# Attention pass: residual addition fused with its row maximum, and the row statistics spread among the score maxima

## The chip, the cores and the metric

The kernel runs on one core of a Trainium2 chip, in one launch. The metric is the device time of that core in microseconds (us), as the median of several executions of the same program. Everything is fp32 at the borders, with bf16 and fp32r copies inside.

## The reference, cut to what matters

The program computes a decoder layer on `x` of 16 sequences by 256 tokens by 256 channels: a time and channel mix, a cross attention to 120 context rows with 16 heads of 16, and a quantised feed-forward layer. The change touches the end of the attention and what the feed-forward layer takes from it.

```python
x = x + _L0_xattn_ref(ctx_1024, _layernorm(x), mask, Wq, Wk, Wv, Wo)
x = x + _L0_ffn_ref(_layernorm(x), W_in, b_in, W_out, b_out)

def _L0_xattn_ref(src, tgt, attention_mask, Wq, Wk, Wv, Wo):
    ...
    attn = jax.nn.softmax(scores, axis=-1)
    out = jnp.einsum('bhts,bhsd->bhtd', attn, v)
    return out.transpose(0, 2, 1, 3).reshape(b, t, d) @ Wo.T

def quantize_a16(x):
    amax = jnp.clip(jnp.max(jnp.abs(x)), 1e-08, None)
    ...
```

The feed-forward layer needs, of each row of the new `x`, mean and variance (for the layer norm), and the largest magnitude of the whole normalised tensor (for `quantize_a16`). The kernel gets that magnitude from each row's maximum and minimum, which the attention pass collects as soon as a row is final.

## The kernel before, in words

`build` runs seven passes. The one changed is `attention_pass`. It works through 16 sequences, called batches here (`b`). Each batch has 256 tokens, that is two tiles of 128 rows (`TILES`), and eight score tiles (`SCORES`, numbered `n` or `p`), each of four heads by 128 rows.

TensorE's program (the function `step` under `block.tensor`) holds, for each `p` of 0 to 7, `scores(b + 2, p)` (L1361, four matmuls into one of two PSUM banks `a_ps_s`), then `logits(b, p)` (L1375, two matmuls into one of two banks `a_ps_p`). After `p` of 1 stand the transposition of the split maxima (L1409) and `weigh(b - 1, ...)` (L1391), after `p` of 5 `weigh(b, ...)`, and at the end of the step `output(b - 1)` (L1400), which writes the attention's result for one batch into the PSUM bank `a_ps_m`. I write s0 to s7 for the score groups, l0 to l7 for the logits, T for the transposition, W for a `weigh` and O for `output`.

VectorE's program holds, for each `n` of 0 to 7, `maxima(b + 2, n)` (L1279), which reduces one score bank to its row maxima `a_top` and so frees the bank: `scores` with number `n` waits on the semaphore `top` for maximum `n - 2`, since there are two banks. Between these maxima stand, by the hand-written order in `step`: after `n` of 1 the copy of the transposed maxima (`rows_of_maxima`, L1300) and `residual(b - 2)`; after `n` of 3 `normalise` (L1306, `a_heads`); and after `n` of 7 the four small instructions of `split` (L1288 to L1294, `top_parts`) and a second `normalise`.

`residual` adds `a_ps_m` to the batch's two tiles of `xs` in one instruction (L1311), increments the semaphore `x`, takes mean and variance of each tile (`bn_stats`, L1315), then the row maximum (L1316) and the row minimum (L1317) of both tiles. `output` of the next batch waits on `x`, since it writes the same bank `a_ps_m`.

ScalarE takes the exponentials (L1260) of the logits, eight per batch; logits `p` wait for exponential `p - 2`. Between them it forms the inverse sums (`sums_inverse`, L1252 and L1254), which `normalise` waits for. In the steps 14 and 15 there are no scores left, and so no maxima. After the loop VectorE runs `residual(14)`, `normalise(15, ...)` and `residual(15)`; the next pass begins with the statistics of all rows.

Of the kernel before, what the change touches and what calls it, by code (L numbers as in the profile page):

```python
# [12 lines left out]
ALU = mybir.AluOpType  # L13
ACT = mybir.ActivationFunctionType
AX = mybir.AxisListType
# [6 lines left out]
B, T, C = 16, 256, 256  # L22
# [12 lines left out]
NEG_HUGE = -1e38  # L35
# [7 lines left out]
def wait(eng, sem, g, per=1, k=0, back=0):  # L43

    if isinstance(g, int) and g < back:
        return
    eng.wait_ge(sem, (g - back) * per + (k + 1))  # L47


def within(g, count=G):  # L50

    return not isinstance(g, int) or 0 <= g < count
# [1117 lines left out]
TILES = T // P  # L1170
# [14 lines left out]
def attention_pass(nc, shared, dram):  # L1185

    with ExitStack() as stack:
        m = Memory(nc, stack, shared["whole"])
        xs, stats, values, x_max, x_min = (shared[n] for n in ("xs", "stats", "values", "x_max", "x_min"))
# [10 lines left out]
        ps_m, ps_top = m.ps("a_ps_m", [P, TILES, C]), m.ps("a_ps_top")  # L1200
        top_bank = ps_top[:].bitcast(BF16)
        s = {n: m.sem("a_" + n) for n in """top_in v_block
            scores top top_split top_tr top_t logits probs sums ln rsum heads wo x""".split()}
# [3 lines left out]
        def part_of_top(part):  # L1207
            return top_parts[:, :, part * H:(part + 1) * H]

        with nc.Block() as block:  # L1210
            @block.sync
            def _(sp):
                def load(b):

                    wait(sp, s["logits"], b, PAIRS, PAIRS - 1, back=SLOTTED)
                    load_rows(sp, dram, q_pack[b % SLOTTED], k_pack[b % SLOTTED], b, rows_in[b % SLOTTED])

                def maxima_rows(b):

                    wait(sp, s["top_t"], b)  # L1220
                    sp.dma_start(q_pack[b % SLOTTED][Q_ROWS:Q_ROWS + PARTS, :, :], top_t[:]).then_inc(s["top_in"], 16)

                load(LOADED_BEFORE)
                maxima_rows(0)
                for b in range(B):
                    if b + 1 < B:
                        maxima_rows(b + 1)
                    if b >= 1 and b + LOADED_BEFORE < B:
                        load(b + LOADED_BEFORE)
# [41 lines left out]
            @block.vector  # L1271
            def _(dve):
                def maxima(b, n):

                    wait(dve, s["scores"], b, SCORES, n)
                    if n == 0:
                        wait(dve, s["top_split"], b, 4, 3, back=1)
                    quad, tile = n // TILES, n % TILES
                    dve.tensor_reduce(top[:, tile, quad * 4:quad * 4 + 4],  # L1279
                                      ps_s[n % 2][:, 0:4 * S2].rearrange("p (h s) -> p h s", h=4), AX.X, ALU.max,  # L1280
                                      negate=True).then_inc(s["top"], 1)

                def split(b):

                    steps = 4
                    wait(dve, s["top"], b, SCORES, SCORES - 1)
                    wait(dve, s["top_tr"], b, back=1)
                    dve.tensor_copy(part_of_top(0), top[:]).then_inc(s["top_split"], 1)  # L1288
                    wait(dve, s["top_split"], b, steps, 0)
                    dve.tensor_tensor(top_rest[:], top[:], part_of_top(0), ALU.subtract).then_inc(s["top_split"], 1)  # L1290
                    wait(dve, s["top_split"], b, steps, 1)
                    dve.tensor_copy(part_of_top(1), top_rest[:]).then_inc(s["top_split"], 1)
                    wait(dve, s["top_split"], b, steps, 2)
                    dve.tensor_tensor(part_of_top(2), top_rest[:], part_of_top(1), ALU.subtract).then_inc(s["top_split"], 1)  # L1294

                def rows_of_maxima(b):
                    wait(dve, s["top_tr"], b)

                    wait(dve, s["top_in"], b, 16, 15, back=1)
                    dve.tensor_copy(top_t[:], top_bank[0:PARTS * H, 0:T]).then_inc(s["top_t"], 1)  # L1300

                def normalise(b, i, o):

                    wait(dve, s["rsum"], b, OCTETS, o)
                    wait(dve, s["wo"], b, back=2)
                    dve.tensor_tensor(heads[i][:, o, :], ps_a[o][:, 0, :], rsum[:, o, :], ALU.mult).then_inc(s["heads"], 1)  # L1306

                def residual(b):
                    two = bass.ds(b * TILES, TILES)
                    wait(dve, s["wo"], b)  # L1310
                    dve.tensor_tensor(xs[:, two, :], xs[:, two, :], ps_m[:], ALU.add).then_inc(s["x"], 1)  # L1311
                    for t in range(TILES):
                        one = bass.ds(b * TILES + t, 1)
                        wait(dve, s["x"], b)
                        dve.bn_stats(stats[:, one, :], xs[:, one, :])  # L1315
                    dve.tensor_reduce(x_max[:, two], xs[:, two, :], AX.X, ALU.max)  # L1316
                    dve.tensor_reduce(x_min[:, two], xs[:, two, :], AX.X, ALU.min)  # L1317

                def step(b, i):
                    ahead = within(b + 2, B)  # L1320
                    for n in range(SCORES):
                        if ahead:
                            maxima(b + 2, n)
                        if n == 1:
                            if within(b + 1, B):
                                rows_of_maxima(b + 1)
                            if within(b - 2, B):
                                residual(b - 2)
                        if n == 3 and within(b - 1, B):
                            normalise(b - 1, 1 - i, 1)  # L1330
                    if ahead:
                        split(b + 2)
                    normalise(b, i, 0)

                for b in range(2):
                    for n in range(SCORES):
                        maxima(b, n)
                    split(b)
                    if b == 0:
                        rows_of_maxima(0)  # L1340
                for b in range(B):
                    step(b, b % 2)
                residual(B - 2)
                normalise(B - 1, (B - 1) % 2, 1)
                residual(B - 1)

            @block.tensor
            def _(pe):
# [45 lines left out]

                def output(b, i):
                    wait(pe, s["heads"], b, OCTETS, OCTETS - 1)
                    wait(pe, s["x"], b, back=1)
                    for t in range(TILES):
                        for o in range(OCTETS):
                            last = pe.matmul(ps_m[:, t, :], heads[i][:, o, t * P:(t + 1) * P], w_o[:, o, :],  # L1400
                                             start=(o == 0), stop=(o == OCTETS - 1))
                    last.then_inc(s["wo"], 1)
# [9 lines left out]
                def step(b, i):  # L1412
                    ahead, behind = within(b + 2, B), within(b - 1, B)
                    for p in range(PAIRS):
                        if ahead:
                            scores(b + 2, p)
                        logits(b, p)
                        if p == 1:
                            if within(b + 1, B):
                                maxima_by_row(b + 1)  # L1420
                            if behind:
                                weigh(b - 1, 1 - i, 1)
                        if p == 5:
                            weigh(b, i, 0)
                    if behind:
                        output(b - 1, 1 - i)
# [6 lines left out]
                for b in range(B):  # L1433
                    step(b, b % 2)
                weigh(B - 1, (B - 1) % 2, 1)
                output(B - 1, (B - 1) % 2)


# [380 lines left out]
```

## Time and profile before

| | us |
|---|---|
| median of 3 runs | 951.41 (950.39 to 951.51) |
| the profiled execution's own time | 950.01 |
| span of its trace | 948.2 |
| PE busy in the span | 775.7 (82%) |
| DVE busy | 694.4 (73%) |
| ACT busy | 550.8 (58%) |

PE is TensorE's matmul row, PEld its weight loads, DVE is VectorE, ACT ScalarE, POOL GpSimd, SP the engine that issues most DMAs. A span is the time from the first to the last recorded instruction; the profiled execution's own time lies 1.8 us above it. The attention pass takes about 595 to 780 us of the span. The busy shares are averages over passes with different limits, so that the pass itself has to be looked at.

### The profile page before, as it was taken

Reading aid. Unit: us, or ns where it says so; the run is one execution under the profiler, and the core shown is the slowest. Engines: PE = TensorE matmul, PEld = TensorE weight load, DVE = VectorE, ACT = ScalarE, POOL = GpSimd, SP = SyncE. Lnnn points to the kernel's source line nnn. Section 1 sums busy time; section 2 is a strip of 40 time slices with the busy share of each in tenths; the row PEclk is TensorE's granted clock in tenths of the full one; section 3 lists DMA queues with packets and bytes.
Section 4 is the critical chain, followed back from the end, with each engine's and each line's share of the span. In section 5 each row is a group of like instructions: output and inputs, shape, how many; then the busy total and the mean of one; then the engine's idle time right before and its main releaser. Section 6 shows DMA issues by size and latency. Waiting matters only on the chain. (4 is left out here: it accounts for less than half of the span.)

```text
span 948.2 us, 14788 instructions
## 1 busy us (share of the span) xinstructions
PE 775.7 (82%) x5192; PEld 596.3 (63%) x5200; DVE 694.4 (73%) x1112; ACT 550.8 (58%) x867; POOL 128.3 (14%) x100
## 2 busy tenths in 40 slices
PE   4919999999459999999995663798999865984998
PEld 4707888888338877888874331566666543441998
DVE  1644999998687676767754883688888746994897
ACT  2637998885345555445543553255555544876993
POOL 2000000000022220222205950000000002330000
PEclk9958999999869999999997878599999996997899
DMA  9940000000110000000005489356665000000022
GB/s 244 230 62 1 1 1 1 0 1 1 36 64 1 1 0 0 0 0 0 0 1 147 103 163 232 63 103 117 117 121 101 5 4 3 1 0 0 26 67 86
DMA packets 49190, 49.88 MB, mean 53 GB/s; under 512 B 16537, under 2 KB 45209, under 8 KB 47481
## 3 DMA queue, kind: packets, MB, share of 16 engines
q1 hardware_dynamic: 49137, 49.18, 23.7%
q8 instruction: 32, 0.52, 0.2%
q14 instruction: 21, 0.17, 0.1%
HBM read 33.37 MB, written 15.40 MB: 51 GB/s over the span
## 5 line engine op out<-in xcount | busy, mean ns | idle before, releaser
L888 PE MATMUL c_ps_h<-c_xk,c_wk 128*128 128x512 f32 x384 | 97.7, 404 | 18.7 <-DVE c_xk L827 9.5
L1279 DVE TENSOR_REDUCE a_top<-a_ps_s 128x4 f32<-128x480 f32 x128 | 78.1, 650 | 28.2 <-PE a_ps_s L1361 27.3
L888 PEld LDWEIGHTS c_ps_h<-c_xk,c_wk 128*128 128x128 f32 x384 | 69.8, 191 | 44.4 <-DVE c_square L853 20.8
L896 PE MATMUL c_ps_o<-c_wv,c_squares 128*128 128x256 f32 x768 | 94.2, 284 | 0.0
L1260 ACT ACTIVATE a_probs<-a_ps_p 120x512 f32<-120x512 f32 x128 | 70.0, 589 | 40.6 <-PE a_ps_p L1375 40.4
L896 PEld LDWEIGHTS c_ps_o<-c_wv,c_squares 128*128 128x128 f32 x768 | 92.7, 192 | 0.1
L1361 PE MATMUL a_ps_s<-k_pack,q_pack 97*128 97x120 bf16 x512 | 52.7, 232 | 29.4 <-PEq L978 15.1
L1707 PE MATMUL o_ps<-w_out,o_hi 128*128 128x256 f32 x256 | 63.3, 289 | 16.0 <-DVE o_lo L1675 15.9
L780 ACT ACTIVATE c_square<-c_ps_h 128x512 f32<-128x512 f32 x64 | 38.3, 598 | 61.0 <-PE c_ps_h L888 58.2
L1361 PEld LDWEIGHTS a_ps_s<-k_pack,q_pack 97*128 97x128 bf16 x512 | 35.8, 104 | 52.4 <-issue 26.4
L1707 PE MATMUL o_ps<-w_out,o_lo 128*128 128x256 f32 x256 | 62.3, 285 | 0.0
L1707 PEld LDWEIGHTS o_ps<-w_out,o_hi 128*128 128x128 f32 x256 | 49.9, 195 | 17.9 <-DVE o_lo L1675 17.9
L1502 ACT ACTIVATE hidden<-h_ps_h,h_b_in,h_back 128x512 f32 (+1 forms) x64 | 48.3, 783 | 17.1 <-PE h_ps_h L1583 14.8
L853 DVE TENSOR_TENSOR c_square<-c_square,c_ps_h 128x512 f32<-128x512 f32 x64 | 43.2, 684 | 17.3 <-ACT c_square L780 15.1
L1583 PE MATMUL h_ps_h<-h_lo,w_in 128*128 128x512 bf16 x128 | 50.0, 391 | 2.2 <-DVE h_lo L1541 1.8
L1375 PE MATMUL a_ps_p<-q_pack,k_pack 100*120 100x256 bf16 x256 | 50.2, 282 | 1.9 <-ACT a_probs L1260 1.7
L1707 PEld LDWEIGHTS o_ps<-w_out,o_lo 128*128 128x128 f32 x256 | 49.9, 195 | 0.0
L1583 PE MATMUL h_ps_h<-h_hi,w_in 128*128 128x512 bf16 x120 | 46.8, 390 | 2.9 <-DVE h_lo L1541 2.9
L1675 DVE SCALAR_TENSOR_TENSOR o_lo<-hidden,out_back,o_hi 128x512 fp32r<-128x512 f32 (+1 forms) x64 | 43.8, 745 | 7.1 <-ACT o_hi L1647 7.1
L1554 DVE TENSOR_REDUCE h_largest<-hidden 128x1 f32<-128x512 f32 (+1 forms) x64 | 41.4, 679 | 9.4 <-ACT hidden L1502 9.1
L857 DVE TENSOR_TENSOR c_squares<-c_square,c_squares 128x512 fp32r<-128x512 f32 x64 | 43.9, 686 | 1.9 <-ACT c_squares L785 0.9
L822 DVE SCALAR_TENSOR_TENSOR c_xk<-c_diff,par,c_xn 128x512 f32<-128x512 f32 x16 | 25.2, 1576 | 24.7 <-POOL c_diff L730 24.7
(261 smaller groups left out, 1808.6 us busy)
## 6 DMA issues: line engine op xcount, KB each, us to landing
q_parts<-p_q_parts SPq DMA_DIRECT2D x48, 128.0 KB, 4.1
q_pack<-q_parts SPq DMA_DIRECT2D x16, 384.0 KB, 5.3
xs<-in_x SPq DMA_DIRECT2D x4, 1024.0 KB, 12.8
q_pack<-q_parts SPq DMA_DIRECT2D x16, 256.0 KB, 6.1
out<-xs SPq DMA_DIRECT2D x16, 256.0 KB, 2.2
k_parts<-s_k_parts SPq DMA_DIRECT2D x24, 120.0 KB, 5.6
k_pack<-k_parts SPq DMA_DIRECT2D x16, 180.0 KB, 5.7
q_pack<-q_parts SPq DMA_DIRECT2D x16, 128.0 KB, 6.3
```

Source lines behind the costliest of these rows:

```text
L853: dve.tensor_tensor(square[:, k % 4, :], square[:, k % 4, :], ps_h[k % 2][:], ALU.mult).then_inc(s["square"], 1)
L857: dve.tensor_tensor(squares[1][:, k - 1, :], square[:, (k - 1) % 4, :], squares[0][:, k - 1, :].bitcast(F32), ALU.subtract).then_inc(s["lo ...
L888: last = pe.matmul(ps_h[h % 2][:], w_k[w_part][:, k, h * P:(h + 1) * P], k_parts[x_part][:, k, :], start=(n == 0 and k == 0), stop=(n == l ...
L896: last = pe.matmul(banks[j // 2][:, (j % 2) * C:(j % 2 + 1) * C], acts[:, k, j * P:(j + 1) * P], weight[:, k, :], start=(n == 0 and k == 0 ...
L1260: act.activation(probs[:, p, :], ps_p[p % 2][0:S2, :], ACT.Exp, scale=HD ** -0.5).then_inc(s["probs"], 1)
L1279: dve.tensor_reduce(top[:, tile, quad * 4:quad * 4 + 4], ps_s[n % 2][:, 0:4 * S2].rearrange("p (h s) -> p h s", h=4), AX.X, ALU.max, negat ...
L1361: last = pe.matmul(ps_s[n % 2][:, j * S2:(j + 1) * S2], q_pack[i][0:Q_ROWS, h, tile * P:(tile + 1) * P], k_pack[i][0:Q_ROWS, h, :], start= ...
L1375: last = pe.matmul(ps_p[p % 2][0:S2, j * T:(j + 1) * T], k_pack[i][0:ALL_ROWS, h, :], q_pack[i][0:ALL_ROWS, h, :], start=True, stop=True)
L1502: act.activation(hidden[:, h, bass.ds(g * GN, GN)], ps_h[h % 4][:], ACT.Gelu, bias=b_in[:, h:h + 1], scale=back[:, h:h + 1]).then_inc(s["g ...
L1583: last = pe.matmul(ps_h[h % 4][:], w_in[:, k, h * P:(h + 1) * P], part[:, k, :], start=(k == 0 and n == 0), stop=(k == CC - 1 and n == 1))
L1675: dve.scalar_tensor_tensor(lo[:, h, :], levels(g, h, h + 1).rearrange("p o t -> p (o t)"), out_back[:, h:h + 1], hi[:, h, :].bitcast(F32), ...
L1707: last = pe.matmul(ps_o[i][t // 2][:, t % 2, :], piece[:, h, t * P:(t + 1) * P], w_out[:, h, :], start=(h == 0 and n == 0 and t % 2 == 0), ...
```

## The change

The addition and the row maximum become one `tensor_tensor_reduce` for each tile: it writes `xs + a_ps_m` back to `xs`, and the running maximum of what it wrote to `x_max`. There are now two increments of `x` for each batch, and `output` waits for both. `bn_stats` moves into `moments`, behind maximum 2; the row minimum moves into `smallest`, behind maximum 6. After the loop the statistics of batch 14 stand behind the last `normalise`.

```diff
                 def residual(b):
-                    two = bass.ds(b * TILES, TILES)
                     wait(dve, s["wo"], b)
-                    dve.tensor_tensor(xs[:, two, :], xs[:, two, :], ps_m[:], ALU.add).then_inc(s["x"], 1)
                     for t in range(TILES):
                         one = bass.ds(b * TILES + t, 1)
-                        wait(dve, s["x"], b)
+                        dve.tensor_tensor_reduce(xs[:, one, :], xs[:, one, :], ps_m[:, t:t + 1, :], 1.0, NEG_HUGE, ALU.add, ALU.max,
+                                                 x_max[:, one]).then_inc(s["x"], 1)
+
+                def smallest(b):
+                    two = bass.ds(b * TILES, TILES)
+                    wait(dve, s["x"], b, TILES, TILES - 1)
+                    dve.tensor_reduce(x_min[:, two], xs[:, two, :], AX.X, ALU.min)
+
+                def moments(b):
+                    for t in range(TILES):
+                        one = bass.ds(b * TILES + t, 1)
+                        wait(dve, s["x"], b, TILES, t)
                         dve.bn_stats(stats[:, one, :], xs[:, one, :])
-                    dve.tensor_reduce(x_max[:, two], xs[:, two, :], AX.X, ALU.max)
-                    dve.tensor_reduce(x_min[:, two], xs[:, two, :], AX.X, ALU.min)
...
+                        if n == 2 and within(b - 2, B):
+                            moments(b - 2)
                         if n == 3 and within(b - 1, B):
                             normalise(b - 1, 1 - i, 1)
+                        if n == 6 and within(b - 2, B):
+                            smallest(b - 2)
...
                 residual(B - 2)
                 normalise(B - 1, (B - 1) % 2, 1)
-                residual(B - 1)
+                for b in (B - 2, B - 1):
+                    if b == B - 1:
+                        residual(b)
+                    moments(b)
+                    smallest(b)
...
-                    wait(pe, s["x"], b, back=1)
+                    wait(pe, s["x"], b, TILES, TILES - 1, back=1)
```

How VectorE's queue reads in one step, from the addition to the last maximum, first in the kernel before (names in brackets are the semaphores that a row waits for; "x2" stands for two like rows in a row):

```order
L1311 TENSOR_TENSOR xs<-xs,a_ps_m 128x512 [waits a_wo]
L1315 BN_STATS stats<-xs 128x6 [waits a_x] x2
L1316 TENSOR_REDUCE x_max<-xs 128x2
L1317 TENSOR_REDUCE x_min<-xs 128x2
L1279 TENSOR_REDUCE a_top<-a_ps_s 128x4 [waits a_scores] x2
L1306 TENSOR_TENSOR a_heads<-a_ps_a,a_rsum 128x256 [waits a_wo,a_rsum]
L1279 TENSOR_REDUCE a_top<-a_ps_s 128x4 [waits a_scores] x4
L1288 CAST top_parts<-a_top 128x2x16 [waits a_top_tr,a_top]
```

Five instructions of the residual stand in a row ahead of maxima 2 and 3, which have nothing between them. The same stretch of the same queue in the changed kernel:

```order
L1312 ISA xs,x_max<-xs,a_ps_m 128x256 [waits a_wo]
L1312 ISA x_max 128x1
L1312 ISA xs,x_max<-xs,a_ps_m 128x256
L1312 ISA x_max 128x1
L1279 TENSOR_REDUCE a_top<-a_ps_s 128x4 [waits a_scores]
L1324 BN_STATS stats<-xs 128x6 [waits a_x] x2
L1279 TENSOR_REDUCE a_top<-a_ps_s 128x4 [waits a_scores]
L1306 TENSOR_TENSOR a_heads<-a_ps_a,a_rsum 128x256 [waits a_wo,a_rsum]
L1279 TENSOR_REDUCE a_top<-a_ps_s 128x4 [waits a_scores] x3
L1318 TENSOR_REDUCE x_min<-xs 128x2 [waits a_x]
L1279 TENSOR_REDUCE a_top<-a_ps_s 128x4 [waits a_scores]
```

Each fused instruction is two rows, the addition over 256 elements and a row of one element that writes the maximum. Four rows now stand ahead of maximum 2, the two statistics between maxima 2 and 3, and the minimum between maxima 6 and 7. No instruction of TensorE, ScalarE, GpSimd or the DMA queues moves.

## Rows read from the trace of the kernel before

**Rows 1.** Stage windows, one cycle: us, then busy us (count) by engine, clock, DMA
```profile
661.48:672.06 10.58, 9.55 (x127) 6.62 (x123) 8.83 (x21) 5.79 (x12) 0.40 (x1) 1.00 0.61 113
```

**Rows 2.** Waits in 588 to 785 us: engine, line, waited for: us, times, longest
```profile
PE a_ps_s L1361 <- DVE a_top L1279: 14.1, 20, 1.0
```

**Rows 3.** Timeline, one cycle: start us, us, engine, line, op [idle before, releaser]
```profile
661.00 0.75 DVE L1315 BATCH_NORM_STATS2 stats<-xs 128x6 f32<-128x256 f32 x2
661.48 0.38 PE L1361 MATMUL a_ps_s<-k_pack,q_pack 97*128 97x120 bf16 x4
661.66 0.67 DVE L1316 TENSOR_REDUCE x_max<-xs 128x2 f32<-128x512 f32 x1
662.25 0.68 DVE L1317 TENSOR_REDUCE x_min<-xs 128x2 f32<-128x512 f32 x1
662.36 1.06 ACT L1260 ACTIVATE a_probs<-a_ps_p 120x512 f32<-120x512 f32 x2
662.84 1.21 DVE L1279 TENSOR_REDUCE a_top<-a_ps_s 128x4 f32<-128x480 f32 x2
663.55 0.39 PE L1361 MATMUL a_ps_s<-k_pack,q_pack 97*128 97x120 bf16 x4 [1.02 <-DVE a_top L1279]
664.11 0.38 PE L1361 MATMUL a_ps_s<-k_pack,q_pack 97*128 97x120 bf16 x4
...
666.51 0.38 PE L1361 MATMUL a_ps_s<-k_pack,q_pack 97*128 97x120 bf16 x4
666.93 1.22 DVE L1279 TENSOR_REDUCE a_top<-a_ps_s 128x4 f32<-128x480 f32 x2 [1.42 <-PE a_ps_s L1361]
...
668.85 0.19 DVE L1294 TENSOR_TENSOR top_parts<-a_top_rest,top_parts 128x32 bf16<-128x32 f32 x1
668.96 0.42 DVE L1306 TENSOR_TENSOR a_heads<-a_ps_a,a_rsum 128x256 f32<-128x256 f32 x1
669.53 1.22 DVE L1279 TENSOR_REDUCE a_top<-a_ps_s 128x4 f32<-128x480 f32 x2 [0.16 <-PE a_ps_s L1361]
669.98 0.28 PE L1409 MATMUL a_ps_top<-ident_b,top_parts 128*128 128x128 bf16 x2
670.67 0.27 DVE L1300 COPY a_top_t<-a_ps_top 48x256 bf16<-48x256 bf16 x1
670.87 0.67 DVE L1311 TENSOR_TENSOR xs<-xs,a_ps_m 128x512 f32<-128x512 f32 x1
672.06 0.38 PE L1361 MATMUL a_ps_s<-k_pack,q_pack 97*128 97x120 bf16 x4
```

**Rows 4.** Timeline: the addition in the first and the last of twelve cycles
```profile
628.57 0.67 DVE L1311 TENSOR_TENSOR xs<-xs,a_ps_m 128x512 f32<-128x512 f32 x1
...
744.89 0.67 DVE L1311 TENSOR_TENSOR xs<-xs,a_ps_m 128x512 f32<-128x512 f32 x1
```

**Rows 5.** Groups by line, DVE: count, busy us, mean ns, idle before
```profile
L1306 DVE TENSOR_TENSOR a_heads<-a_ps_a,a_rsum 128x256 f32<-128x256 f32 x32 | 13.3, 416 | 8.2 <-ACT a_rsum L1254 8.1
L1311 DVE TENSOR_TENSOR xs<-xs,a_ps_m 128x512 f32<-128x512 f32 x16 | 10.7, 672 | 4.1 <-PE a_ps_m L1400 4.1
L569 DVE TENSOR_TENSOR_SCAN t_num_s<-t_e_old,t_ev 128x1028 f32<-128x1028 f32 x8 | 18.3, 2292 | 0.0
L1675 DVE SCALAR_TENSOR_TENSOR o_lo<-hidden,out_back,o_hi 128x512 fp32r<-128x512 f32 x48 | 32.9, 745 | 0.0
```

**Rows 6.** Timeline: DVE instructions of one element, in the next pass
```profile
786.59 0.15 DVE L1521 TENSOR_SCALAR h_all<-h_all 128x1 f32<-128x1 f32 x1 [2.32 <-POOL h_all L1442]
786.78 0.16 DVE L1522 RECIPROCAL h_scale<-h_all 128x1 f32<-128x1 f32 x1
```

**Rows 7.** Timeline: step 14, and the end of the pass
```profile
753.44 0.19 DVE L1294 TENSOR_TENSOR top_parts<-a_top_rest,top_parts 128x32 bf16<-128x32 f32 x1
...
754.15 0.28 PE L1409 MATMUL a_ps_top<-ident_b,top_parts 128*128 128x128 bf16 x2
...
776.94 0.69 DVE L1311 TENSOR_TENSOR xs<-xs,a_ps_m 128x512 f32<-128x512 f32 x1 [2.09 <-PE a_ps_m L1400]
...
778.92 0.68 DVE L1317 TENSOR_REDUCE x_min<-xs 128x2 f32<-128x512 f32 x1
```

## The prediction, made before the changed kernel was run

> **What bounds the kernel now.** I read the page first: no engine is busy all through, so I cut the attention pass out with the stage windows, then asked for its waits, and then read one cycle of it as a timeline. A cycle is one step `b`, from one s2 to the next. The window of one cycle lasts 10.58 us; PE is busy for 9.55 us of it at a granted clock of 1.00, DVE for 8.83, ACT for 5.79 [rows 1]. So TensorE paces the pass, and what can be won is the time in which it stands. The list of waits puts 14.1 us of PE's idle time down to one cause: a score group waits for a DVE maximum to free its bank [rows 2]. The timeline shows the place [rows 3]: s2 starts at 661.48, and s4, two groups on, starts only at 663.55, behind 1.02 us of idle time, because maximum 2 starts at 662.84. DVE is not slow there but has the wrong work in front: `bn_stats` at 661.00, x_max at 661.66, x_min at 662.25. Later it idles, 1.42 us ahead of maximum 6 at 666.93 and 0.16 us ahead of maximum 0 at 669.53. This repeats in twelve cycles: the addition starts at 628.57 in the first and at 744.89 in the last, 116.32 us for eleven distances, 10.57 us each [rows 4]. Only in these (steps 2 to 13) do a residual and score maxima meet.
>
> **Pitches that I use**, start to start [rows 3]. A score group to its maximum: 666.51 to 666.93, 0.42. A maximum to the score group that it releases: 662.84 to 663.55, 0.71. A maximum to the next DVE instruction: 669.53 to 670.67 for two, 0.57 each. Both `bn_stats`: 661.00 to 661.66, 0.66. The minimum: 662.25 to 662.84, 0.59.
>
> **The path that decides, s2 to s5.** Before, s5 starts 2.63 us after s2 (661.48 to 664.11) [rows 3]. After the change, if DVE is free when s2 is done, maximum 2 starts at s2 + 0.42; the two `bn_stats` follow at + 0.57 and take 0.66; maximum 3 then starts at s2 + 1.65 and releases s5 at + 0.71, which is s2 + 2.36. The gain is 0.27 us a cycle. It isn't the whole 1.02 us, because the statistics now stand between maxima 2 and 3: s4 comes early, at s2 + 1.13, and PE then stops at s5 instead. ScalarE doesn't decide: its exponentials 2 and 3 start at 662.36 and run for 1.06 us, so they end at s2 + 1.94, ahead of s5, and logits 5 behind s5 find them done. From s5 on to the next s2 PE runs the same instructions, 7.95 us (664.11 to 672.06), if DVE keeps up.
>
> **Does DVE keep up?** The minimum now stands behind maximum 6 and costs 0.59 us there. Maximum 7 and `split` move by that. T follows: the last small instruction of `split` started at 668.85 and takes 0.19, now 0.59 later, ready at 669.63, ahead of T at 669.98. Of the 0.59 the idle time ahead of maximum 0 takes 0.16 (0.24, if `a_heads`, started at 668.96, lets its successor start 0.33 later as half of the pair of `bn_stats` does). So the copy and the fused pair start 0.35 to 0.43 us later against PE: 671.22 to 671.30 in place of 670.87. Maximum 2 can't start before the next s2 + 0.42, 672.48. The room for the fused pair is thus **1.18 to 1.26 us**. Every microsecond that its four rows take beyond it lengthens each cycle by as much.
>
> **What the fused pair costs.** No row before shows this instruction. Its main part adds a PSUM and an SBUF operand over 256 elements; the nearest row is the PSUM product of `a_heads`, also 128x256, at 416 ns [rows 5]. From 256 to 512 elements such a row goes from 416 to 672 ns, 1.0 ns an element above 160 ns fixed [rows 5]. Low end: 0.33 us, the pitch of a 256-element `bn_stats`, with the successor overlapped. High end: the only row before with a running result from element to element is the scan, 2292 ns for 1028 elements, (2292 - 160) / 1028 = 2.07 ns an element; at that pace 256 elements take 0.69 us. The row of one element: 0.15 us, and 0.19 from one to the next where each waits for the last [rows 6]; low end 0, if it is hidden in the main part's own end. Together for two tiles: 0.66 to 1.76 us. I take 2 x (0.416 + 0.15) = **1.13 us**: the row that it is nearest to is the product at one element a clock, since a maximum has one operation in its loop and this scan two, and the read of a maximum has to wait for the last element. That is inside the room, by only 0.05 to 0.13 us.
>
> A rule of the Trainium skill speaks against this: the page Vector Engine (DVE) Microarchitecture Reference, in Points that are easy to get wrong, says that a scalar-tensor-tensor instruction with two SBUF sources that aren't bf16 runs at half throughput, having no port left for the accumulator. No row here has an accumulator; the row of two such sources without one, `o_lo`, takes 745 ns for 512 elements [rows 5], which is not half pace. One source of the fused instruction lies in PSUM, so that the rule needn't hold here; by it the sum would be that of rival 2.
>
> **What is removed and moved at no cost.** The x_max row (0.59 us of pitch, twelve times) leaves the path, and its work is in the fused pair. `a_heads` follows maximum 3 at 0.57 us and so starts 0.27 us earlier against s2. O, which waits for both increments of `x`, stands behind s6 (666.51), over 4 us behind the pair. The new waits on `x` ahead of `bn_stats` and the minimum are met by then, with a maximum between. The maxima's DMA starts 0.4 us later, and their reader, l0 of the next step, stands just ahead of the next T, some 9 us on. The instruction counts of the other engines don't change.
>
> **Edges.** In step 14 T stands at 754.15, and `split` started its last row at 753.44 [rows 7]; with the minimum ahead (0.59) and a latency of 0.25 it is ready at 754.28, so + 0.13 us. At the end the addition starts at 776.94 and the minimum ends at 779.60 [rows 7]; now the pair takes 1.13, the statistics 0.66 and the minimum 0.68, ending near 779.46 with a step of 0.05 for the wait: - 0.14. Batch 14's statistics fit into the 2.09 us that DVE waits for the last O [rows 7].
>
> **Sum**: 12 x (-0.27) + 0.13 - 0.14 = -3.25, rounded to -3.2 us. The profiled execution took 950.01 us (span 948.2), so 946.8 for a like one. The median of the runs shown is 951.41, 1.40 above that execution, so **948.2 us** for the median. A measurement of this kernel can tell about 0.2%, 1.9 us, from no change.
>
> **Rivals.**
> 1. *The pair takes 1.3 to 1.55 us and eats the gain.* For it: the margin is thin, 0.1 us a row more suffices, and a new instruction is rarely cheaper than its neighbours. Against it: the row of the product, 416 ns. At 1.45 us the cycle is longer by 0.23 than forecast, 12 x 0.23 = 2.8 us, with 0.3 more at the end: 951.41 - 3.25 + 3.1 = 951.3, no change.
> 2. *Slower: the running maximum goes at the scan's pace.* The place is maximum 2, which then starts late in each cycle. The main part takes 0.69 and the read 0.19, 1.76 us for both tiles, 0.54 beyond the room of 1.22: + 6.5 us over twelve cycles, and + 0.6 at the end, on the forecast's -3.25: 951.41 + 3.9 = 955.3 us. It decides from a pair of 1.22 + 0.27 = 1.49 us on; below that it isn't slower than before. For it: the scan's rows. Against it: one operation in the loop, and the reductions here, which also keep a running maximum, go at a pitch of 0.57 us for 480 elements, 1.2 ns an element.
> 3. *More gain: s5 doesn't wait for the statistics*, and ScalarE becomes the bound: logits 5 follow exponential 3, at s2 + 1.94 + about 0.1, in place of s5 + 0.22 = s2 + 2.85. That is 0.8 us a cycle, 9.7 us: 941.7. Against it: the order puts both `bn_stats` ahead of maximum 3, whatever they cost.
>
> **How the numbers follow.** Forecast 0.64, rival 1 0.18, rival 2 0.12, rival 3 0.06. The forecast's own range: a pitch read to 0.05 us over twelve cycles is 0.6, the low end of the pair gives nothing more inside the cycle and 0.4 at the end, and the runs shown spread by 1.1: 947 to 950. With rival 1 the range is 946.8 to 952.2, which leaves out rivals 2 and 3, 0.18. Faster by over 0.2% is the forecast, rival 3 and a little of rival 1: 0.72; within 0.2% the rest of rival 1: 0.15; slower 0.13.
>
> **What the changed profile would show.** Right: the cycle of 10.57 us becomes 10.30; s4 waits for little and s5 for about 0.6 us on a DVE maximum; the fused rows are near 0.42 and 0.15, and maximum 2 starts as soon as s2 is done, 0.42 behind it. Wrong: a main row near 0.7, or maximum 2 starting more than 0.5 us behind s2 (rivals 1 and 2); or s5 going straight behind l4 (rival 3). A T that waits for `split` in each cycle would mean that the minimum's new place costs something.

## The result, and the profile after

The changed kernel takes 946.7 us (median of 15 runs, 945.18 to 950.04). The kernel before, run beside it, takes 949.9 us (15 runs, 948.48 to 952.03). The ratio is 0.9967, with a 95% interval of 0.9957 to 0.9978: 3.1 us less, between 2.1 and 4.1. The profiled execution of the changed kernel took 947.2 us, its span is 945.4.

The first lines of the page, the span and the busy time by engine:

```profile
span 945.4 us, 14820 instructions
...
PE 780.9 (83%) x5192; PEld 597.5 (63%) x5200; DVE 683.8 (72%) x1144; ACT 551.3 (58%) x867; POOL 128.4 (14%) x100
```

The list of waits of the attention pass, the line that answers to [rows 2]:

```profile
PE a_ps_s L1376 <- DVE a_top L1279: 6.8, 20, 0.4
```

In this list TensorE stands 6.8 us for the maxima, where it stood 14.1. The 7.3 us by which the list shrank are not the gain, as the timeline below shows. The groups of VectorE by line, in the attention pass; the two rows of the fused instruction have no counterpart before, `bn_stats` has moved to L1324:

```profile
L1312 DVE CUSTOM_DVE_ANT_0 xs<-xs,a_ps_m 128x256 f32<-128x256 f32 x32 | 11.9, 405 | 2.8 <-PE a_ps_m L1415 2.8
...
L1312 DVE DVE_READ_ACCUMULATOR2_ANT x_max<- 128x1 f32 x32 | 2.4, 74 | 0.0
```

One cycle of the timeline (PE, DVE and ACT), to be held against [rows 3]. s2 is the row at 661.07:

```profile
660.22 0.40 DVE L1312 CUSTOM_DVE_ANT_0 xs<-xs,a_ps_m 128x256 f32<-128x256 f32 x1
660.56 0.07 DVE L1312 DVE_READ_ACCUMULATOR2_ANT x_max<- 128x1 f32 x1
660.56 0.40 DVE L1312 CUSTOM_DVE_ANT_0 xs<-xs,a_ps_m 128x256 f32<-128x256 f32 x1
660.90 0.07 DVE L1312 DVE_READ_ACCUMULATOR2_ANT x_max<- 128x1 f32 x1
661.07 0.38 PE L1376 MATMUL a_ps_s<-k_pack,q_pack 97*128 97x120 bf16 x4
...
661.49 0.66 DVE L1279 TENSOR_REDUCE a_top<-a_ps_s 128x4 f32<-128x480 f32 x1 [0.52 <-PE a_ps_s L1376]
661.51 0.38 PE L1376 MATMUL a_ps_s<-k_pack,q_pack 97*128 97x120 bf16 x4
...
662.06 0.74 DVE L1324 BATCH_NORM_STATS2 stats<-xs 128x6 f32<-128x256 f32 x2
662.20 0.22 PEld L1376 LDWEIGHTS a_ps_s<-k_pack,q_pack 97*128 97x128 bf16 x4 [0.34 <-DVE a_top L1279]
662.20 0.38 PE L1376 MATMUL a_ps_s<-k_pack,q_pack 97*128 97x120 bf16 x4
...
662.72 0.64 DVE L1279 TENSOR_REDUCE a_top<-a_ps_s 128x4 f32<-128x480 f32 x1
...
663.42 0.38 PE L1376 MATMUL a_ps_s<-k_pack,q_pack 97*128 97x120 bf16 x4 [0.42 <-DVE a_top L1279]
...
666.81 0.68 DVE L1318 TENSOR_REDUCE x_min<-xs 128x2 f32<-128x512 f32 x1
...
671.36 0.38 PE L1376 MATMUL a_ps_s<-k_pack,q_pack 97*128 97x120 bf16 x4
```

The reader is to see three things. The second main part starts at the same moment as the first read (660.56), so the two tiles cost 0.68 us and not 1.13. Maximum 2 starts 0.42 us behind s2, after VectorE has idled for 0.52. And s5 (663.42) is now the group that waits, behind maximum 3, which follows the statistics: s2 to s5 takes 2.35 us, from 2.63. The whole cycle is 10.29 us (661.07 to 671.36). The line from the list of waits leaves out that s4 (662.20) comes late too: it starts 0.69 us behind s3 (661.51), where s3 follows s2 at 0.44, and this wait stands at the weight load and at no row of PE. So the gain is read from the distance of s2 to s5, 0.28 us a cycle, and not from the list.

The starts of the copy of the transposed maxima (L1300), which stands once in each step, give every cycle: 10.57 or 10.58 us eleven times before, 10.30 on average over the ten between the first and the last after. From its row in step 2 to that in step 14 the sum is 126.08 us before and 122.92 after, 3.16 less.

### The profile page after: what moved, and what is told of

Read it like the earlier page. It is cut to its first block and busy times, and to the rows that moved or that the text cites. A ratio compares the mean times of both kernels' runs of the same rounds, so it can differ in the third digit from the quotient of the medians.

```text
span 945.4 us, 14820 instructions
## 1 busy us (share of the span) xinstructions
PE 780.9 (83%) x5192; PEld 597.5 (63%) x5200; DVE 683.8 (72%) x1144; ACT 551.3 (58%) x867; POOL 128.4 (14%) x100
## 5 line engine op out<-in xcount | busy, mean ns | idle before, releaser
L1279 DVE TENSOR_REDUCE a_top<-a_ps_s 128x4 f32<-128x480 f32 x128 | 80.1, 650 | 32.8 <-PE a_ps_s L1376 31.8
L785 ACT ACTIVATE c_squares<-c_square 128x512 fp32r<-128x512 f32 x64 | 40.0, 625 | 5.3 <-DVE c_square L853 5.3
```

The lines of the kernel that those rows point to most:

```text
L1279: dve.tensor_reduce(top[:, tile, quad * 4:quad * 4 + 4], ps_s[n % 2][:, 0:4 * S2].rearrange("p (h s) -> p h s", h=4), AX.X, ALU.max, negat ...
```

## The experiments

The theory was that of the prediction: time is set by the path from s2 over maximum 2, what stands behind it, and maximum 3 to s5, and what stands ahead of maximum 2 is free up to a room. The standing rival, called "work counts" below, was that VectorE's total work in the pass decides, so that the fused instruction brings the gain and the places don't matter. Each cycle below is the distance of L1300 from step to step; each ratio is against runs of the kernel before on the same chip. e1 to e4 ran on one chip and e5 to e7 on another, so that kernels are compared by their ratios.

| run | cycle, us | ratio to before, 95% interval | us |
|---|---|---|---|
| before | 10.57 | | 949.9 |
| the change | 10.30 | 0.9967, 0.9957 to 0.9978 | 946.7 |
| e1, fused instruction alone | 9.95 | 0.9921, 0.9907 to 0.9935 | 943.1 |
| e2, moves alone | 10.33 | 0.9962, 0.9950 to 0.9974 | 946.7 |
| e3, statistics behind maximum 3 | 9.76 | 0.9882, 0.9866 to 0.9899 | 938.6 |
| e4, two extra reductions | 11.01, four of 12.4 to 12.6 | 1.0107, 1.0091 to 1.0122 | 959.8 |
| e5, one extra reduction | 10.42 | 0.9968, 0.9956 to 0.9980 | 948.1 |
| e6, as e3, not fused | 9.76 | 0.9900, 0.9885 to 0.9916 | 941.5 |
| e7, as e3, and ScalarE's order | 9.65 | 0.9877, 0.9862 to 0.9892 | 938.9 |

**e1: the fused instruction alone.** The statistics and the minimum go back behind the pair.

```diff
                             if within(b - 2, B):
                                 residual(b - 2)
+                                moments(b - 2)
+                                smallest(b - 2)
-                        if n == 2 and within(b - 2, B):
-                            moments(b - 2)
...
-                        if n == 6 and within(b - 2, B):
-                            smallest(b - 2)
```

> The fused addition and maximum alone: statistics and minimum stay where they were, in a row behind the pair, ahead of maximum 2. Theory (the path from s2 to s5 decides): the row ahead of maximum 2 shrinks from 2.55 us to 0.69 + 0.66 + 0.59 = 1.94, so maximum 2 starts at s2 + 0.75, maximum 3 at s2 + 1.32, s5 at s2 + 2.03 where the kernel before has 2.63 and the changed one 2.35: a cycle of 9.97 us, 7 to 8 us under the kernel before, about 4 under the changed kernel. Rival (what counts is VectorE's work in the pass, wherever it stands): the same instructions as the changed kernel, so the same time, 3 us under the kernel before.

It took 7.1 us less than the kernel before (950.17 to 943.09) with cycles of 9.95 us. Its timeline:

```profile
657.08 0.40 DVE L1312 CUSTOM_DVE_ANT_0 xs<-xs,a_ps_m 128x256 f32<-128x256 f32 x1
...
658.27 0.38 PE L1374 MATMUL a_ps_s<-k_pack,q_pack 97*128 97x120 bf16 x4
...
659.01 1.21 DVE L1279 TENSOR_REDUCE a_top<-a_ps_s 128x4 f32<-128x480 f32 x2
...
659.71 0.39 PE L1374 MATMUL a_ps_s<-k_pack,q_pack 97*128 97x120 bf16 x4 [0.40 <-DVE a_top L1279]
...
660.27 0.38 PE L1374 MATMUL a_ps_s<-k_pack,q_pack 97*128 97x120 bf16 x4
```

Maximum 2 starts 0.74 us behind s2 and s5 2.00 us, against 0.75 and 2.03 expected. The rival falls: with the same instructions as the changed kernel, only at the old places, the cycle is 0.35 us shorter. So once the addition is fused, the two moves together cost more than they give; e3 shows that it is the statistics.

**e2: the moves alone.** The addition and the maximum stay two instructions, at the places of the change.

```diff
-                    for t in range(TILES):
-                        one = bass.ds(b * TILES + t, 1)
-                        dve.tensor_tensor_reduce(xs[:, one, :], xs[:, one, :], ps_m[:, t:t + 1, :], 1.0, NEG_HUGE, ALU.add, ALU.max,
-                                                 x_max[:, one]).then_inc(s["x"], 1)
+                    two = bass.ds(b * TILES, TILES)
+                    dve.tensor_tensor(xs[:, two, :], xs[:, two, :], ps_m[:], ALU.add).then_inc(s["x"], TILES)
+                    wait(dve, s["x"], b, TILES, TILES - 1)
+                    dve.tensor_reduce(x_max[:, two], xs[:, two, :], AX.X, ALU.max)
```

> The moves alone: the addition of both tiles and the row maximum as two separate instructions, statistics behind maximum 2, minimum behind maximum 6. Theory: 0.71 + 0.59 = 1.30 us ahead of maximum 2, against a room of 1.18 to 1.26 us, so the cycle is 10.30 plus 0.04 to 0.12: 2 to 3 us under the kernel before, and within 1 us of the changed kernel, since there the fused instruction is hidden. Rival (work counts): no work is removed, so the time is that of the kernel before.

It took 3.5 us less than before, as much as the change itself, with cycles of 10.33 us against 10.30. The rival, which expected the time of the kernel before, falls here too. Its timeline:

```profile
658.95 0.67 DVE L1311 TENSOR_TENSOR xs<-xs,a_ps_m 128x512 f32<-128x512 f32 x1
...
659.65 0.69 DVE L1313 TENSOR_REDUCE x_max<-xs 128x2 f32<-128x512 f32 x1
659.79 0.38 PE L1376 MATMUL a_ps_s<-k_pack,q_pack 97*128 97x120 bf16 x4
...
660.26 0.65 DVE L1279 TENSOR_REDUCE a_top<-a_ps_s 128x4 f32<-128x480 f32 x1
```

The addition and the maximum take 1.31 us here (658.95 to 660.26) and the fused pair 0.68, and yet the cycle differs by 0.03: nearly all of the fused instruction's saving lies in VectorE's idle time ahead of maximum 2. The room is 1.28 us, 1.31 less the 0.03. The changed kernel's own timeline gives 1.27, from the start of the pair to maximum 2 (660.22 to 661.49).

**e3: the statistics one place later**, behind maximum 3 and the heads product, all else as in the change.

```diff
-                        if n == 2 and within(b - 2, B):
-                            moments(b - 2)
                         if n == 3 and within(b - 1, B):
                             normalise(b - 1, 1 - i, 1)
+                        if n == 3 and within(b - 2, B):
+                            moments(b - 2)
```

> The changed kernel with the two statistics behind maximum 3 and the heads product, so that maxima 2 and 3 follow each other. Theory: maximum 2 at s2 + 0.42, maximum 3 at s2 + 0.99, s5 free at s2 + 1.70; then exponential 3 on ScalarE decides, logits 5 at about s2 + 2.05, a cycle of 9.75 us; 9.5 to 10.5 us under the kernel before, 6 to 7 under the changed one. Rival (work counts): the time of the changed kernel.

11.5 us less than before (950.17 to 938.63), with the expected cycle of 9.76 us. That is 1 us more than the upper end of what was expected, 10.5; its interval, 9.6 to 12.7 us, reaches well below that end. The rival, which expected the time of the change, is excluded. Its timeline:

```profile
656.82 0.38 PE L1376 MATMUL a_ps_s<-k_pack,q_pack 97*128 97x120 bf16 x4
...
657.24 1.22 DVE L1279 TENSOR_REDUCE a_top<-a_ps_s 128x4 f32<-128x480 f32 x2 [0.51 <-PE a_ps_s L1376]
...
657.69 2.18 ACT L1260 ACTIVATE a_probs<-a_ps_p 120x512 f32<-120x512 f32 x4
...
657.96 0.38 PE L1376 MATMUL a_ps_s<-k_pack,q_pack 97*128 97x120 bf16 x4
...
658.32 0.43 PE L1390 MATMUL a_ps_p<-q_pack,k_pack 100*120 100x256 bf16 x2
...
658.59 0.38 PE L1376 MATMUL a_ps_s<-k_pack,q_pack 97*128 97x120 bf16 x4
...
658.81 0.43 PE L1390 MATMUL a_ps_p<-q_pack,k_pack 100*120 100x256 bf16 x2
```

Now s5 starts at s2 + 1.77, and ScalarE runs its exponentials without a gap (four in 2.18 us from 657.69), with logits 4 and 5 at their pace. This was rival 3 of the prediction: it is the bound that comes next, but only once the statistics don't stand between maxima 2 and 3.

**e4 and e5: extra work ahead of maximum 2.** Row maxima of both tiles into a scratch tile that nobody reads, two in e4, whose edit is shown, and one in e5 (`range(1)`).

```diff
+                def largest_again(b, again):
+                    two = bass.ds(b * TILES, TILES)
+                    wait(dve, s["x"], b, TILES, TILES - 1)
+                    dve.tensor_reduce(x_again[:, again, two], xs[:, two, :], AX.X, ALU.max)
...
                             if within(b - 2, B):
                                 residual(b - 2)
+                                for again in range(2):
+                                    largest_again(b - 2, again)
```

> The changed kernel with two more row maxima of both tiles (0.59 us each, into a scratch tile that nobody reads) behind the fused pair, ahead of maximum 2. Theory: the pair with them takes 0.69 + 1.18 = 1.87 us, 0.6 to 0.7 over the room of 1.18 to 1.26, so the cycle is 10.9 to 11.0 us, 7 to 8 us over the changed kernel and 3 to 5 over the kernel before; maximum 2 starts late, 1.0 to 1.1 us behind s2. Rival (work counts): 14 us over the changed kernel, 1.18 us a cycle. If the room is not there at all, also 14.

> The changed kernel with one more row maximum of both tiles (0.59 us, into a scratch tile that nobody reads) behind the fused pair. Theory (a room, then one for one): pair and extra take 0.68 + 0.11 + 0.60 = 1.39 us, 0.11 over the room of 1.28 that the moves-only run bounds (1.31 there lengthened the cycle by 0.03), so a cycle of 10.41 and 1 to 1.5 us over the changed kernel, with no cycle at the lower clock level since TensorE stands only 0.1 us longer. Rival (VectorE's work counts): 7 us over the changed kernel.

The cycles came out as worked out: 11.01 us with two, 10.42 with one. The stretch ahead of maximum 2 in e4:

```profile
661.29 0.40 DVE L1313 CUSTOM_DVE_ANT_0 xs<-xs,a_ps_m 128x256 f32<-128x256 f32 x1
...
662.08 1.28 DVE L1324 TENSOR_REDUCE a_x_again<-xs 128x2 f32<-128x512 f32 x2
...
663.27 0.65 DVE L1280 TENSOR_REDUCE a_top<-a_ps_s 128x4 f32<-128x480 f32 x1
```

From the room of 1.28 on, a cycle grows one for one: 1.98 us ahead of maximum 2 in e4 (661.29 to 663.27) is 0.70 over the room, and the cycle is 0.71 longer; e5 is 0.12 longer where 0.11 was expected. In time e5 lies at 0.9968, not to be told from the change: its interval is 2.3 us wide and that of the change 2.1, too wide to resolve the expected 12 x 0.12 = 1.4 us. The rival's 7 us are excluded. But e4 took 9.6 us more than before, 13 more than the change, where 7 to 8 were expected; its time is near the rival's number. The cycles say why it isn't the rival: seven of eleven are 11.01 us and four are 12.4 to 12.6, where the rival wants 10.30 + 1.18 = 11.48 in each. The stage windows of e4 (us, busy us and count of PE, PEld, DVE, ACT and POOL, granted clock, DMA):

```profile
640.00:650.00 10.00, 9.06 (x118) 6.33 (x119) 8.41 (x23) 4.85 (x10) 0.34 (x1) 1.00 0.63 112
650.00:660.00 10.00, 8.58 (x83) 5.63 (x82) 6.81 (x18) 4.54 (x11) 0.06 (x1) 0.83 0.64 118
660.00:670.00 10.00, 8.58 (x113) 5.74 (x111) 8.51 (x21) 5.65 (x12) 0.40 (x1) 1.00 0.66 120
```

and the rows of PE that lead into the slow piece (a timeline again):

```profile
651.34 0.39 PE L1384 MATMUL a_ps_s<-k_pack,q_pack 97*128 97x120 bf16 x4 [0.81 <-DVE a_top L1280]
...
652.56 0.38 PE L1384 MATMUL a_ps_s<-k_pack,q_pack 97*128 97x120 bf16 x4 [0.61 <-DVE a_top L1280]
...
653.09 1.70 PE L1414 MATMUL a_ps_a<-a_probs,v_block 120*32 120x256 f32 x16
654.54 1.95 PE L1414 MATMUL a_ps_a<-a_probs,ones_block 120*32 120x256 f32 x16
```

The granted clock is 0.83 over 650 to 660 us: a part of that stretch ran at the lower of the two levels, 1.2 in place of 2.4 GHz. The sixteen matmuls of the sums, 1.05 us elsewhere, took 1.95. Just before, TensorE had stood twice for a maximum, 0.81 and 0.61 us. All four long cycles hold such a stretch (0.83 to 0.86), and they are about 1.4 to 1.6 us longer each (12.4 to 12.6 less 11.01), some 6 us. Other cycles, as that of the timeline from 662 to 673 us, have the same two waits and keep the clock, so what sets it off in one and not in another stays open, and that the waits do is not shown. In the changed kernel the clock is 1.00 from 628 to 774 us; in the kernel before, with one wait of 1.02 us in each cycle, it is 1.00 from 628 to 780.

**e6: the best place so far without the fused instruction.** The addition and maximum of e2, the statistics of e3.

```diff
-                    for t in range(TILES):
-                        one = bass.ds(b * TILES + t, 1)
-                        dve.tensor_tensor_reduce(xs[:, one, :], xs[:, one, :], ps_m[:, t:t + 1, :], 1.0, NEG_HUGE, ALU.add, ALU.max,
-                                                 x_max[:, one]).then_inc(s["x"], 1)
+                    two = bass.ds(b * TILES, TILES)
+                    dve.tensor_tensor(xs[:, two, :], xs[:, two, :], ps_m[:], ALU.add).then_inc(s["x"], TILES)
+                    wait(dve, s["x"], b, TILES, TILES - 1)
+                    dve.tensor_reduce(x_max[:, two], xs[:, two, :], AX.X, ALU.max)
...
                         if n == 3 and within(b - 1, B):
                             normalise(b - 1, 1 - i, 1)
+                        if n == 3 and within(b - 2, B):
+                            moments(b - 2)
```

> The addition and the row maximum as two separate instructions, with the statistics behind maximum 3 and the heads product, and the minimum behind maximum 6: the best placement so far, without the fused instruction. Theory: 1.31 us ahead of maximum 2 against a room of 1.28, so a cycle of 9.76 plus 0.03: within 1 us of the same placement with the fused instruction, 10 to 12 under the kernel before. Rival (the fused instruction carries a part of the gain here): 3 us or more over the fused one.

The cycle is 9.76 us, the same as e3's. The ratios, 0.9900 and 0.9882, have intervals that overlap; the difference of their middles, 1.7 us, is more than the 1 us expected. A part of it is the end of the pass, where the pair is on the path: from L1300 of step 14 to the end of the last minimum e3 takes 24.50 us and e6 25.21, 0.71 more. The rest isn't resolved. In the cycles the fused instruction buys nothing here.

**e7: both queues.** As e3, with the statistics ahead of the heads product and the minimum behind maximum 5, and ScalarE's inverse of the last batch's sums behind exponential 3.

```diff
-                        if p == 1 and within(b - 1, B):
+                        if p == 3 and within(b - 1, B):
                             sums_inverse(b - 1, 1)
...
-                        if n == 2 and within(b - 2, B):
+                        if n == 3 and within(b - 2, B):
                             moments(b - 2)
                         if n == 3 and within(b - 1, B):
                             normalise(b - 1, 1 - i, 1)
-                        if n == 6 and within(b - 2, B):
+                        if n == 5 and within(b - 2, B):
                             smallest(b - 2)
```

> The changed kernel with the statistics behind maximum 3 but ahead of the heads product, the minimum behind maximum 5, and on ScalarE the inverse of the sums of the batch before moved from behind exponential 1 to behind exponential 3. Theory (with VectorE out of the way, exponentials 2 and 3 pace the middle of the cycle, and they wait for the inverse ahead of them): logits 4 and 5 no longer wait for ScalarE, W starts about 0.2 us earlier against s2, a cycle of 9.5 to 9.6 us, 2 to 3 us under the run with the statistics behind maximum 3. Rival (TensorE's own work is the bound by now, or the later heads product holds up maximum 4): no change against that run, or slower.

A part of the expectation failed. The cycle fell to 9.65 us, by 0.11 and not by 0.2, and the time, 0.9877 to before, can't be told from e3's 0.9882. Its timeline:

```profile
657.74 0.38 PE L1376 MATMUL a_ps_s<-k_pack,q_pack 97*128 97x120 bf16 x4
...
658.16 1.22 DVE L1279 TENSOR_REDUCE a_top<-a_ps_s 128x4 f32<-128x480 f32 x2 [0.86 <-PE a_ps_s L1376]
...
659.44 0.38 PE L1376 MATMUL a_ps_s<-k_pack,q_pack 97*128 97x120 bf16 x4
...
659.98 1.07 PE L1406 MATMUL a_ps_a<-a_probs,v_block 120*32 120x256 f32 x16
```

s5 starts at s2 + 1.70, which is exactly the two maxima in a row (0.42 + 0.57 + 0.71). ScalarE is out of the way, and the path over the maxima is the bound again, at its own length; W starts at s2 + 2.24, in e3 at s2 + 2.35. e3 and e7 are the fastest kernels of this study, both 8 to 9 us under the change by their ratios.

## Why the prediction was right or wrong, point by point

**The level, wrong.** The measured median, 946.7 us, lies 0.1 us under the range of 946.8 to 952.2. The step that failed is the one from the difference to the median: "The median of the runs shown is 951.41, 1.40 above that execution, so 948.2". Fifteen runs of the kernel before gave 949.9, so the three shown had stood 1.5 us high, while the profiled execution, 950.01, lay at that level: the prediction's 946.8 "for a like one" needed no addition. The range didn't catch it, as its term for the level, 1.1 us, was the spread of those three runs; the fifteen spread over 3.6 us. How far the level moves can be read from the passes ahead of the change, which run the same instructions in every kernel here. The first maximum of the attention pass started at these times (the row gives shortest, median and longest duration in ns, then first and last start in us), in the kernel before:

```profile
L1279 DVE TENSOR_REDUCE a_top<-a_ps_s x128: 643/647/659, 595.3 to 752.1; 128x4 f32<-128x480 f32 x128
```

and in e3:

```profile
L1279 DVE TENSOR_REDUCE a_top<-a_ps_s x128: 637/648/658, 593.2 to 740.7; 128x4 f32<-128x480 f32 x128
```

They are 2.1 us apart, with 595.8 in the changed kernel; over all nine kernels, one execution each, the first maximum starts between 593.2 and 597.0 (e5). Where in those passes it arises was not followed up.

**The difference, right within its interval.** A gain of 3.25 us was forecast; measured were 3.1 (2.1 to 4.1). Its first two terms, the twelve cycles and the edge in step 14, gave 3.11, and the trace has 3.16. The edge rests on a latency of 0.25 us from the last row of `split` to T, for which the prediction names no row; in the changed kernel T follows that row at 0.25 (751.14 to 751.39). The last term, the end of the pass, was too small, as told below under the fused pair.

**The path from s2 to s5, right.** 2.36 us forecast, 2.35 in the trace; cycle 10.30 forecast, 10.30 measured; s5 waits on a maximum in place of s4, as said. e1 and e3 moved the same path by the amounts that its terms give.

**The fused pair, mis-sized.** The step "2 x (0.416 + 0.15) = 1.13 us" measured 0.68: the main part is 404 ns at the median with a pitch of 0.34, and the read's 72 ns run beside the next main part. The low end given for the pair, 0.66, was nearly it. In the cycles this error stayed hidden, because the pair lay inside the room in either case; the margin was 0.6 us and not 0.05 to 0.13. At the end of the pass, where the pair is on the path, it shows: 0.14 us of gain were forecast there, and from L1300 of step 14 to the end of the last minimum 25.14 us (754.46 to 779.60) became 24.51 (751.71 to 776.22), 0.63 less. In e2, with the moves and without the fused instruction, it is 25.21, so that the 0.63 come from the pair. The rows are, in the kernel before (its last minimum stands in [rows 7]):

```profile
754.46 0.28 DVE L1300 COPY a_top_t<-a_ps_top 48x256 bf16<-48x256 bf16 x1 [0.50 <-PE a_ps_top L1409]
```

and in the changed kernel:

```profile
751.71 0.28 DVE L1300 COPY a_top_t<-a_ps_top 48x256 bf16<-48x256 bf16 x1
...
775.55 0.67 DVE L1318 TENSOR_REDUCE x_min<-xs 128x2 f32<-128x512 f32 x1
```

By the traces the pass thus became 3.16 + 0.63 = 3.79 us shorter; the time, whose interval ends at 4.1, can't tell this from the forecast.

**The room, right to 0.02 us.** 1.18 to 1.26 us was forecast, 1.28 follows from e2, and e4 and e5 show the one-for-one growth behind it.

**The rivals.** Rival 1 and rival 2 fell with the size of the pair. The price that rival 2 gave to an excess was right in the cycle; e4 showed a cost that it had left out, the clock. With one of its two sources in PSUM the fused row takes 404 ns for 256 elements, no slower than the plain product of 416 ns [rows 5]. The Trainium skill's rule of half throughput for a scalar-tensor-tensor with two non-bf16 SBUF sources (Vector Engine (DVE) Microarchitecture Reference, Points that are easy to get wrong), had it held for this instruction too, would have made rival 2 true. With two SBUF sources no run here tries the fused instruction. Rival 3 fell for this order, and e3 made it true by moving the statistics one place.

**What the prediction did not ask** is whether the order of the change was a good one for its parts. Its own terms held the answer: without the 0.66 us of the statistics between the two maxima s5 comes at s2 + 1.70.

## What to carry to other kernels

When two buffers alternate between a producer and a consumer, an instruction put between two of the consumer's releases lengthens the producer's path by its full pitch, as long as nothing else bounds it (in e3 ScalarE did next), while one put into the consumer's idle time is free up to that idle time. So find for each piece of work the place whose next release is furthest from being waited for, before making the work itself smaller. Here one place decided 8 us, while the fused instruction, at the places of the change, gave 0.03 us a cycle and 0.7 at the end in the traces, and nothing that the medians resolve. A forecast from a few runs has to carry the spread of the level as a term of its own, beside the terms of the change.

## What was not expected of the hardware

The fused addition and maximum of 256 elements takes 404 ns, its read of the accumulator 72 ns, and the next one starts together with that read: 0.34 us a tile, 0.68 us for two, where addition and maximum of two tiles took 1.31 apart in e2. And in e4, where TensorE stands for 0.81 and 0.61 us in each cycle, four of eleven cycles ran partly at 1.2 GHz and lost 1.4 to 1.6 us each, about twice the 0.71 that the extra work had added to a cycle; in the other seven, with the same two waits, the clock stayed, and why is open.
